# Other load order at the start of a cross-attention and FFN kernel: key weights before x, key projection before the transposes

**Profile.** The page is one execution under the profiler, slowest core; times in us unless marked ns, Lnnn a source line. Parts: engine busy times, 40 slices in busy tenths (PEclk is TensorE's granted clock), DMA queues, the critical chain, the costliest instruction groups (busy, mean ns, idle before and its releaser), DMA issues.

```text
span 210.9 us, 4136 instructions; the slowest of 8 cores (206.9 to 210.9 us)
## 1 busy us (share of the span) xinstructions
PE 192.5 (91%) x1160; PEld 138.6 (66%) x1160; DVE 163.7 (78%) x248; ACT 110.9 (53%) x260; POOL 153.5 (73%) x141
## 2 busy tenths in 40 slices
PE   5479999988799999999999989999859999999983
PEld 5369866877688977889898847864324444444441
DVE  2589267798953957989798968889999999988911
ACT  0052522799836827688988978446612532432030
POOL 2398304797944948989797927496999999999730
PEclk9955599999999999999999999999988999999999
DMA  5999997137318063654620000013050432523721
GB/s 129 251 313 326 315 300 246 27 119 185 139 30 287 6 195 127 200 182 142 209 110 2 2 3 0 0 31 71 2 101 0 103 72 80 149 50 103 199 99 50
DMA packets 24831, 26.12 MB, mean 124 GB/s; under 512 B 16502, under 2 KB 17642, under 8 KB 24298
## 3 DMA queue, kind: packets, MB, share of 16 engines
q1 hardware_dynamic: 24618, 25.79, 41.6%
q0 software_dynamic: 192, 0.08, 0.2%
HBM read 19.91 MB, written 2.12 MB: 104 GB/s over the span
## 4 chain that ended last, share of the span: by engine, by line
PE 58%; POOL 10%; DVE 10%; issue 9%; DMA 6%; ACT 4%; SPq 1%; DVEq 0%; ACTq 0%; POOLq 0%
PE psum L1024 14%; PE psum L1003 9%; POOL hid L356 3%; POOL hq L359 3%; PE psum L950 3%; PE psum L1040 3%; DMA hid<-w_proj 3%; PE psum L904 3%; PE psum L907 3%; PE psum L911 3%; DMA x_all<-x 3%; PE psum L939 2%; PE psum L1001 2%; ACT prob L474 2%; PE psum L894 2%
## 5 line engine op out<-in xcount | busy, mean ns | idle before, releaser
L356 POOL TENSOR_TENSOR hid<-hid,hmag 128x2048 f32<-128x2048 f32 x8 | 29.2, 3646 | 14.9 <-DVE hmag L703 14.9
L474 ACT ACTIVATE prob<-prob,nmx 128x77 f32<-128x77 f32 x128 | 34.6, 352 | 2.1 <-DVE nmx L663 2.1
L1003 PE MATMUL psum<-wfc_t,xn 128*128 128x512 bf16 x128 | 32.8, 379 | 0.0
L1024 PE MATMUL psum<-wpj_t,prob 128*128 128x512 bf16 x128 | 30.1, 390 | 0.6 <-ACT prob L526 0.6
L359 POOL TENSOR_TENSOR hq<-hid,hmag 128x2048 bf16<-128x2048 f32 x8 | 29.2, 3649 | 1.1
L442 POOL TENSOR_TENSOR hq<-hid,hmag 128x512 bf16<-128x512 f32 x24 | 26.5, 1132 | 1.4 <-DVE hid L757 1.4
L1024 PEld LDWEIGHTS psum<-wpj_t,prob 128*128 128x128 bf16 x128 | 12.8, 100 | 16.4 <-issue 2.8
L1003 PEld LDWEIGHTS psum<-wfc_t,xn 128*128 128x128 bf16 x128 | 12.5, 97 | 14.5
L693 DVE TENSOR_REDUCE ham<-hid 128x32 f32<-128x1024 f32 x16 | 19.1, 1210 | 3.4 <-DMA hid<-w_proj 3.4
L950 PE MATMUL psum<-pairs 124*128 124x66 f32 (+1 forms) x160 | 20.7, 272 | 0.9 <-DVE xn_lo L631 0.8
L521 ACT ACTIVATE hid<-psum 128x512 f32<-128x512 f32 x24 | 13.9, 600 | 14.4 <-PE psum L1003 13.9
(11 more groups left out here) (113 smaller groups left out, 435.1 us busy)
## 6 DMA issues: line engine op xcount, KB each, us to landing
bias_in<-bias SPq DMA_DIRECT2D x8, 616.0 KB, 7.8
hid<-w_fc SPq DMA_DIRECT2D x4, 1024.0 KB, 10.9
hid<-w_proj SPq DMA_DIRECT2D x4, 1024.0 KB, 6.1
x_all<-x SPq DMA_DIRECT2D x8, 256.0 KB, 7.7
out<-x_all SPq DMA_DIRECT2D x8, 256.0 KB, 2.3
wfc_t<-wk SPq DMA_DIRECT2D x1, 1024.0 KB, 8.3
wpj_t<-wq SPq DMA_DIRECT2D x2, 512.0 KB, 10.2
wfc_t<-wv SPq DMA_DIRECT2D x1, 1024.0 KB, 11.9
```

Of the source, the lines that this page charges most:

```text
L356: nc.gpsimd.tensor_tensor(w, w, magic, ALU.add).then_inc(wchunk_sum, 1)
L474: last = nc.scalar.activation(part, part, ACT.Exp, bias=nmx[:, t % 2, h:h + 1])
L1003: last = nc.tensor.matmul(bank[k], xq_t[:, t % 2, c, :], wfc_t[:, c, k * D:(k + 1) * D], start=False, stop=c == DC - 1)
L1024: last = nc.tensor.matmul(bank[D_BANKS[t % 2]], hq_t[:, t % 2, c, :], wpj_t[:, c, :], start=False, stop=c == FC - 1)
```

**Timings so far.**

- time, median of 3 runs: 211.51 us (211.15 to 211.82)
- the profiled execution's own time: 212.42 us
- its span on the slowest core (core 1): 210.9 us
- spans of the eight cores: 206.9 to 210.9 us
- busy share: TensorE, VectorE, GpSimd, ScalarE: 91%, 78%, 73%, 53%
- granted TensorE clock in slices 1 to 8 of 40, in tenths: 9 9 5 5 5 9 9 9
- DMA busy share in the same slices, in tenths: 5 9 9 9 9 9 7 1

**Computes.**

```python
xn = layernorm(x)
q, k, v = xn @ wq.T, ctx @ wk.T, ctx @ wv.T            # 16 heads of 32
a = softmax(q k.T / sqrt(32) + bias)                    # 77 keys
x = x + (a v) @ proj_w.T + proj_b
h = gelu(block_quant(layernorm(x)) @ block_quant(w_fc).T + b_fc)       # 2048 wide
out = x + block_quant(h) @ block_quant(w_proj).T + b_proj
```

**Modification.** Context and key weights are loaded first, then the first four x tiles, the query weights, the value weights, the three small bias vectors, and the other four x tiles. On TensorE the key projection comes before the transposes of the first four normed tiles. No other engine's list is changed.

```diff
+            load_weight(ctx_sb[:], ctx_t, ctx_loaded)
+            load_weight(wk_raw, wk, wk_loaded)
             for t in range(QT):
                 load_x(t)
-            load_weight(ctx_sb[:], ctx_t, ctx_loaded)
+            for i in range(2):
+                part = slice(i * (D // 2), (i + 1) * (D // 2))
+                load_weight(wq_raw[:, :, part], wq[:, part], wq_loaded[i])
+            load_weight(wv_raw, wv, wv_loaded)
             load_b(b_fc, B_FC, F // D)
             load_b(proj_b, B_PROJ, 1)
             load_b(b_proj, B_OUT, 1)
-            load_weight(wk_raw, wk, wk_loaded)
-            for i in range(2):
-                part = slice(i * (D // 2), (i + 1) * (D // 2))
-                load_weight(wq_raw[:, :, part], wq[:, part], wq_loaded[i])
             for t in range(QT, TILES):
                 load_x(t)
-            load_weight(wv_raw, wv, wv_loaded)
             load_bias(0)
...
             for i in range(WARM_UP):
                 nc.tensor.transpose(bank[V_BANK].bitcast(BF16)[:, 0:P], ident_bf[:], ident_bf[:])
-            for t in range(QT):
-                transpose_xn(t)
-
             pe.wait_ge(ctx_loaded, 16)
             pe.wait_ge(wk_loaded, 16)
...
             last.then_inc(k_done, 1)
+            for t in range(QT):
+                transpose_xn(t)
             pe.wait_ge(wq_hi_ready, 1)
             queries(0, 0, 0)
             queries(0, 1, 1)
```

**Estimate beforehand.** Up to the queries the kernel was taken as bound by TensorE, before that by the first loads. Queries at 21.6 against 22.3 us win 0.7 us, giving 210.8 us, 8 times in 10 between 209.0 and 212.7.

**Effect.** Slower: a run takes 1.3% more time than it did.

The changed kernel took 214.32 us (median of 4 executions, 213.87 to 214.65) against 211.45 us of the kernel before (median of 4), a ratio of 1.0128 (95% interval 1.0099 to 1.0157): 2.9 us slower.

The account below looks back on a forecast made before the run.

Parts of the forecast that it names:

- The outline: Start of kernel: key weights land near 9 to 9.5 us, key projection to 16, transposes to 20, queries about 21.6 us.
- the later x tiles of the second half have slack: Loads of the later x tiles: they come some 4 us later but had slack.
- what follows moves with the queries: After the queries' start: everything following should shift with it, 0.7 us won.
- 12.9 + 8.7 is 21.6: Way to the queries: last x lands at 12.9 us, wq_hi is ready 8.7 us later, queries at 21.6 us.
- 22.3: Old start of the queries in us, after the 6.74 us key projection, against which the new start was set.
- 0.7 us won: Queries' start: 21.6 against 22.3 us, not the 6 us moved, because the normed tiles' slack is used up.
- the TensorE side of the forecast: Before the queries: projection 9.3 to 16 us, transposes to 20, last ScalarE tile copy and 1.05 us wq_hi copy, queries 21.6.
- rise as long after the queries' start as before: TensorE's clock in the queries: expected to rise at an unchanged delay after their start.
- strongest rival: Idle stretch between transposes and queries keeps clock low one more query and value projection, about 2 us: 213.0 us; slower 0.27.

**Why the prediction was wrong.**

**Main cause.** The changed kernel lost its 2.9 us mainly because the query projection starts later: with the key projection moved ahead, nothing on TensorE covers the way from the x tiles over their transposes to ScalarE's copies. TensorE stood idle for 2.0 to 2.6 us in front of the queries on every core, which start at 22.1 us as a mean of the cores instead of 21.0; two query groups later the delay was 1.5 us. With ScalarE's table load (1.28 us) and its 1.05 us copy into the high part of the query weights moved out of that way, and nothing else, the changed kernel was as fast as the old one (ratio 1.0003, 0.9970 to 1.0036, in place of 1.0128); the same move in the old kernel gained nothing (1.0017, 0.9988 to 1.0045).

**The outline was right.** The forecast had the key weights at 9 to 9.5 us (9.6 on the slowest core), the projection until about 16 us (14.3 to 16.7 on the cores), the transposes until 20 us (19.9 as a mean), then ScalarE's two copies and the queries. It was right too that the later x tiles of the second half have slack, and that what follows moves with the queries: on the slowest core 1.36 us at the value projection, 1.4 us at the end.

**The step that failed is the sum "12.9 + 8.7 is 21.6", set against 22.3**: the landing of the last x tile, the way from there to the copied query weights, and the old start of the queries. It gave 0.7 us won. As a mean of the cores 1.07 us were lost, 22.10 against 21.03. The larger part of the miss, 1.27 us, is the 22.3, which was one core's (next paragraph). The other 0.5 us lie in the sum: the last tile landed at 12.7 us as a mean (forecast 12.9), but from there to the copied weights it took 9.0 us, and 0.4 us between the end of that copy and the first query matmul was not counted. On the slowest core the landing was mis-sized as well: 13.74 us (issued at 4.50, 9.2 us to landing), and VectorE, which before had done its first two tiles while the others were still loading, took the four one after another from 11.93 us and came to the last one 0.35 us after it had landed. So the sum there is 13.74 + 8.91 + 0.35, the 23.00 us measured. By the TensorE side of the forecast, the transposes' end at 20 us was right, but the 1.6 us from there to the queries, for ScalarE's last two copies, were 2.2 as a mean.

**The baseline was one core's.** 22.3 us is the start on the slowest core of before, read from the end of its key projection; its own first query matmul began at 22.02. Two of the eight cores started at 18.6 and 19.6 us, since their granted clock rose to its upper level during the key projection (0.97 on core 2 from 17 to 20 us, 0.50 on core 1). After the change no core started before 21.2 us, because the start no longer hangs on the projection. The mean thus lost 1.07 us where one core's row promised a gain.

**The spread.** Over the executions the slowest core lost more than the mean, 2.4 us against 1.2. VectorE took up the first x tile between 9.2 and 11.9 us on the eight cores, where before it was 3.7 to 4.5, and a late landing now goes straight into the start, which before was held by the projection. The runs point to the load order for the wider spread: the slowest core lay 1.4 us above the mean in the old kernel, 1.5 with the old loads and either the moved copy or TensorE's new order; with the new loads it was 2.5 in the changed kernel, 2.2 under TensorE's old order, 1.9 with the moved copy and 2.4 with TensorE's idle stretch filled (medians of 2 to 18 executions). The clock has a share in it that no run took apart: the three slowest cores of the changed kernel's trace were those whose granted clock stayed at 0.50 until 26 us.

**The clock.** The forecast expected it to rise as long after the queries' start as before, and named a longer low stretch as its strongest rival, with 213.0 us. The rival came partly true. The two query groups grew by 0.4 us as a mean. Filling the idle stretch with 16 transposes cut them to 5.9 us and returned about 0.8 of the 1.28%, but the time stayed 0.5% above the old kernel's (1.0024 to 1.0073), which itself, without an idle stretch, began these groups at the lower clock on six of eight cores. The moved copy also shortened the idle stretch, to 0.9 us, so how its gain divides into start and clock stays open; its trace has the start 0.8 us sooner and the groups 0.5 us shorter.

**The halves.** The new load order with the old TensorE order took about 218 us, the new TensorE order with the old loads 217.33 us; each alone lengthens the serial way to the queries by several us, and together they nearly cancel, to a loss of 2.9.

**What to carry to other kernels.**

An operation that seems to hold up the path may be covering another engine's work; before moving it, add up the whole serial way that it leaves bare, with table loads, copies and the steps between engines, from the landing of the load that now comes last. Where a rearrangement ties the start of a stage to loads, judge it by the rows of all cores: the slowest core takes the latest landing. An idle stretch in front of dense matmuls can cost a second time, in the clock behind it: here the two groups took 5.9 us with the stretch filled and 7.36 without. But having no such stretch did not secure the upper clock; the old kernel took 6.96 us.

**What the runs showed of the hardware.**

On core 0 of the changed kernel the granted clock was up in the idle stretch ahead of the queries and fell in the queries behind it. The windows view (stretch and its length in us, busy us and number of instructions of each engine, granted clock as a share of 2.4 GHz, DMA share, GB/s):

```profile
core 0: us, PE busy (x) PEld busy (x) DVE busy (x) ACT busy (x) POOL busy (x), PEclk, DMA share, GB/s
15.00:18.87 3.87, 3.87 (x19) 3.27 (x18) 3.05 (x3) 2.48 (x4) 3.87 (x5) 0.50 0.98 322
18.87:21.19 2.32, 0.00 (x1) 0.03 (x1) 2.32 (x5) 2.30 (x5) 1.74 (x6) 0.99 1.04 376
22.00:25.00 3.00, 3.00 (x9) 2.33 (x8) 2.96 (x9) 1.33 (x2) 2.61 (x4) 0.56 0.95 286
26.00:28.43 2.43, 2.43 (x13) 1.88 (x11) 2.30 (x6) 0.37 (x1) 1.52 (x3) 1.00 0.96 272
```

The lower level, 1.2 GHz, was granted while TensorE was busy from 22 to 25 us, behind 2.32 us without a matmul. The clock followed what TensorE did with a delay: 0.50 while it transposed, 0.99 while it then stood idle, 0.56 in the queries behind that. The Trainium skill's page "TensorE: Matmul & The Clock Gate", Part 1, says that the slow state is the default and activity lifts it. The trace agrees, with that delay: 1.00 after some microseconds of queries. On cores 4, 5 and 7 the clock had not risen by the idle stretch and was 0.50 until 26 us; with 211.2 to 212.3 us these were the slowest three.

Eight cores with the same program differ in this already before the change. The same 32 matmuls of the key projection took 6.95 us on six cores, and 4.67 and 4.49 us on the two where the clock rose within them; these two ended at 206.9 and 207.4 us, the six at 208.6 to 210.9.

ScalarE's first table load took 1.28 us and the next copy began 1.29 us after its start. The Trainium skill's page "ScalarE: Activation LUTs", section "What ACT_TABLE_LOAD costs", gives about 1283 ns for the load, which agrees, and about 1380 ns of drain on top for each switch, which this first load did not show, nor the later one at 129.01 us, behind which the next instruction began after 1.29 us.
